# One tile's state sums move to VectorE, and a softplus half and its neighbours change slots in a Mamba scan

## What was changed

Chunk tile 0 joins the tiles whose states VectorE sums, so TensorE's state sums run over three tiles (192 columns) instead of four (256), and the skip term's multiply-add of channel tile 0 goes in three pieces instead of two. VectorE's first step of the second softplus half goes from slot 6 to slot 7 and its second step from slot 7 to slot 8; ScalarE does its part of that half before its decays of slot 6, and the square one slot later. In the first pair (late) these slots are one later, and ScalarE's second-half decays are spread over slots 1 to 5 differently. For the chunks up to the first of the second pair, GpSimd forms all 16 states of g, where ScalarE formed 4 of them before.

```diff
-VECTOR_TILES = [k for k in range(UN) if k // ET >= HC or k % ET]
+VECTOR_TILES = [k for k in range(UN) if k // ET >= HC or k % ET or k == 0]
...
-            ps_y = ps[:, 5, 0:HL]
+            ps_y = ps[:, 5, CH:HL]
...
-            hcp = sb("hc_for_pe", [128, HC, NS, CH])
+            hcp = sb("hc_for_pe", [128, HC - 1, NS, CH])
...
-                            for n in range(NS - GA, NS):
+                            for n in range(NS - GA if q >= NC + 1 else NS, NS):
...
-                            second = [0, 8, 8, 8, 8] if late else [3, 9, 6, 5, 3, 4, 2]
+                            second = [0, 2, 8, 8, 8, 6] if late else [3, 9, 6, 5, 3, 4, 2]
...
                                 log1p_square(n, 0)
+                                softplus_parts(n, 1)
                             if 5 <= k < len(second):
                                 decays(i, 1, sum(second[:k]), sum(second[:k + 1]))
-                            if more and k == 6 + late:
-                                softplus_parts(n, 1)
-                            if more and k == 7 + late:
+                            if more and k == 8 + late:
                                 log1p_square(n, 1)
...
-                        n = slice(b * NS // 2, (b + 1) * NS // 2 - (GA if b and q >= 2 else 0))
+                        n = slice(b * NS // 2, (b + 1) * NS // 2 - (GA if b and q >= NC + 1 else 0))
...
-                            out = hcp[:, c, :, :]
+                            out = hcp[:, c - 1, :, :]
...
-                        skips = i * 3 + 2 + et
+                        skips = i * 4 + 3 + et
...
-                            dve.scalar_tensor_tensor(xb[q][:, et, 0:HL], xb[q][:, et, 0:HL], wo(i, "dp", et), ps_y, ALU.mult, ALU.add).then_inc(s_yd, 1)
+                            dve.scalar_tensor_tensor(xb[q][:, et, CH:HL], xb[q][:, et, CH:HL], wo(i, "dp", et), ps_y, ALU.mult, ALU.add).then_inc(s_yd, 1)
...
-                        at = slice(0 if et else HL, L)
-                        dve.scalar_tensor_tensor(xb[q][:, et, at], xb[q][:, et, at], wo(i, "dp", et), y[p][:, et, at], ALU.mult, ALU.add)\
-                           .then_inc(s_yd, 1)
+                        for at in [slice(0, L)] if et else [slice(0, CH), slice(HL, L)]:
+                            dve.scalar_tensor_tensor(xb[q][:, et, at], xb[q][:, et, at], wo(i, "dp", et), y[p][:, et, at], ALU.mult, ALU.add)\
+                               .then_inc(s_yd, 1)
...
                                 softplus_of_small(n, 0)
-                                softplus_of_large(n, 1)
                             if i and k == 5:
                                 residual(i - 1)
                             if more and k == 7 + late:
+                                softplus_of_large(n, 1)
+                            if more and k == 8 + late:
                                 softplus_of_small(n, 1)
```

## What the kernel has to compute

```python
delta = softplus(einsum('blr,er->ble', delta, dtw) + dtb)
dA = exp(delta[..., None] * -exp(a_log))              # 256 channels x 16 states
mi = delta[..., None] * Bm[:, :, None, :] * xb[..., None]
def scan_fn(carry, inp):
    h, v = carry
    dA_t, mi_t, C_t = inp
    v = 0.6 * v + mi_t
    h = dA_t * h + v
    y_t = einsum('ben,bn->be', h, C_t)                # sum over 16 states
    return ((h, v), y_t)
y = ys + dp * xb
y = y * silu(z)
return einsum('ble,de->bld', y, ow)
```

## The kernel as it stood

| | before |
|---|---|
| time, median of three runs | 1000.41 us (996.9 to 1004.87) |
| the profiled execution: its time, its span | 995.32 us, 993.5 us |
| PE busy in the span | 936.4 us (94%) |
| DVE busy | 729.6 us (73%) |
| ACT busy | 765.7 us (77%) |
| POOL busy | 630.6 us (63%) |
| DVE, PE, ACT, POOL busy in the stretch 300 to 725 us | 401.86, 410.12, 359.92, 375.26 of 425 us |

### Its profile

How to read it: one execution, slowest core, us unless ns; L and a number is a source line. 1 busy time by engine, 2 the same in 40 slices (tenths; PEclk the granted TensorE clock), 3 DMA queues, 4 the chain that set the end, 5 groups by cost and what they waited for, 6 DMA issues and landing times. The chain is left out here.

```text
span 993.5 us, 11187 instructions
## 1 busy us (share of the span) xinstructions
PE 936.4 (94%) x3088; PEld 524.6 (53%) x3088; DVE 729.6 (73%) x972; ACT 765.7 (77%) x1625; POOL 630.6 (63%) x580
## 2 busy tenths in 40 slices
PE   7999999987899999999899998999889599999998
PEld 3447777763344455444444543535334244688886
DVE  4715555554578999999999999999889765345454
ACT  5467888867988887997979979888652247699996
POOL 0073444531577889889898898989889306344443
PEclk9999999998879979899898999998779799999999
DMA  6201041102011122212111112112224130202020
GB/s 218 86 25 61 28 151 39 68 15 79 27 59 45 62 66 73 76 45 85 66 64 65 65 64 65 64 64 76 76 85 164 35 119 1 86 1 96 26 82 12
DMA packets 28126, 66.61 MB, mean 67 GB/s; under 512 B 4928, under 2 KB 5184, under 8 KB 27936
## 3 DMA queue, kind: packets, MB, share of 16 engines
q1 hardware_dynamic: 28064, 65.89, 19.5%
HBM read 63.39 MB, written 2.49 MB: 66 GB/s over the span
## 5 line engine op out<-in xcount | busy, mean ns | idle before, releaser
L1521 DVE TENSOR_TENSOR_SCAN h<-decay,ps_m 128x1024 f32<-128x1024 f32 x128 | 292.5, 2285 | 16.0 <-PE ps_m L1011 9.7
L1011 PE MATMUL ps_m<-g,su 80*128 80x512 f32 x512 | 269.7, 652 | 23.3 <-DVE h L1521 9.6
L1344 POOL TENSOR_TENSOR hc_for_vector<-h,cb 128x1024 f32<-128x1024 f32 x96 | 228.4, 2379 | 14.1 <-DVE u L1436 6.0
L574 POOL TENSOR_TENSOR hidden_low_f<-hidden_f,hidden_high_f 128x512 fp32r<-128x512 f32 x96 | 124.0, 1291 | 159.2 <-ACT hidden_f L523 159.2
L1196 ACT ACTIVATE decay<-w,aneg 128x256 f32<-128x256 f32 x512 | 213.2, 495 | 2.8 <-DVE w L1427 1.8
L1011 PEld LDWEIGHTS ps_m<-g,su 80*128 80x128 f32 x512 | 98.2, 203 | 153.1 <-issue 127.5
L696 DVE TENSOR_TENSOR hidden_low_f<-ps_f,hidden_high_f 128x512 fp32r<-128x512 f32 x96 | 66.4, 691 | 123.1 <-ACT ps_f L520 117.6
L1311 POOL TENSOR_TENSOR g<-xn 64x512 f32<-64x512 f32 (+1 forms) x128 | 109.1, 854 | 31.5 <-DVE xn L1480 23.8
L568 POOL TENSOR_TENSOR w_low_f<-w,w_high_f 128x512 fp32r<-128x512 f32 x32 | 39.5, 1304 | 93.0 <-DVE gates_f L661 93.0
L1344 POOL TENSOR_TENSOR hc_for_pe<-h,cb 128x1024 f32<-128x1024 f32 x32 | 75.4, 2355 | 14.8 <-PE ps_m L1023 8.0
L522 ACT ACTIVATE hidden_high_f<-ps_f,b 128x512 fp32r<-128x512 f32 x96 | 66.4, 692 | 22.2 <-PE ps_f L401 14.5
(11 more groups left out here) (207 smaller groups left out, 1662.2 us busy)
## 6 DMA issues: line engine op xcount, KB each, us to landing
cb<-c_scratch SPq DMA_DIRECT2D x64, 512.0 KB, 3.6
gates_spread_f<-g_scratch SPq DMA_DIRECT2D x64, 256.0 KB, 4.8
w<-in_w SPq DMA_DIRECT2D x32, 256.0 KB, 5.7
x_res<-in_x SPq DMA_DIRECT2D x4, 256.0 KB, 3.7
x_scratch<-x_res SPq DMA_DIRECT2D x4, 256.0 KB, 4.4
w<-in_conv_w SPq DMA_DIRECT2D x1, 1024.0 KB, 8.4
out_x<-a SPq DMA_DIRECT2D x4, 256.0 KB, 4.3
w<-in_w_in SPq DMA_DIRECT2D x1, 674.0 KB, 9.3
```

Of the source, the lines that this page charges most:

```text
L574: pool.tensor_tensor(hl[:, q % RING, :], hf[:, q % RING, :], hh[:, q % RING, :].bitcast(F32), ALU.subtract)\
L1011: mm = pe.matmul(ps[:, 2 * et + b, :], su[c % 2][:, et * 128:(et + 1) * 128], g[c % 2][:, b * NS // 2:(b + 1) * NS // 2, :], start=True, s ...
L1344: pool.tensor_tensor(out, h[un % HR][:, :, :], cb[:, q % CBR, :, :], ALU.mult).then_inc(s_hc, 1)
L1521: dve.tensor_tensor_scan(h[un % HR][:, :, :].rearrange("p n t -> p (n t)"), decay[:, half, et, ch, :, :].rearrange("p n t -> p (n t)"), ps ...
```

## On the chip

Change in run time: -0.65%.

Over 20 runs each, the changed kernel takes 998.0 us (993.41 to 1024.33) against 1004.46 us (996.87 to 1008.96): a ratio of 0.9935, with a 95% interval of 0.9915 to 0.9955, or about 6.5 us off. The longest run, 1024.33 us at a mean granted clock of 0.896, is left out of the ratio. The execution that was profiled is one of the longer ones, 1000.28 us with a span of 998.5 us, while the one of the kernel before, 995.32 us, is shorter than all 20 of its runs here. So the two spans do not show the gain; the traces are read here for what happens inside a pair.

A forecast was written before the change was run, and what follows sets the result against it. VectorE and TensorE, both nearly full, take turns: VectorE sets the pace to slot 8, then waits for TensorE. State sums -6, first pair -2, last pair +1.3, about -7 us: 993.5 us, range 985 to 1003.

The forecast's parts named there:

- the prediction's own terms for them: Softplus move takes away a 1.25 us wait in slot 6 of steady pairs; first pair gains 2 us.
- The first pair: ScalarE hands 28 kernel columns, 9.4 us, to GpSimd and spreads its decays later: put at 2 us gained.
- TensorE's narrower state sums: 32 records a pair lose a quarter of their columns, 2.0 us; about 0.9 us a pair gained, some 6 us.
- VectorE wait for TensorE from slot 9 on: Steady pairs, at the carry addition: waits for TensorE's products, 1.00 us first, 0.2 to 0.3 us later.
- the relief: TensorE saves 2.0 us a pair in state sums, three quarters in slots 9 to 11, where VectorE waits.
- these two cancel: VectorE's added work, about 1.3 us a pair, against the 1.25 us wait in slot 6 that the softplus move removes.
- VectorE's added 1.3 us a pair: A 1.19 us reduction in slot 2 plus an estimated 0.2 us for splitting a multiply-add, where VectorE has no slack.
- the 1.25 us wait: Slot 6 of steady pairs: VectorE stands for ScalarE's second softplus half; moving that half one slot later removes it.
- the last pair: It has no softplus to gain from and pays 1.3 us.
- The strongest case for a slower kernel: TensorE's relief swallowed, GpSimd waiting for VectorE's buffer, 1.3 us paid in eight pairs: about 1010 us; slower by over 1%, 0.10.

The follow-up runs named there:

- the last set: Whole change, change without its tile, and that with narrower sums and no reduction, side by side: 994.7, 989.15 and 983.32 us; kernel before 1002.75 us.

## Review

### Why the prediction was right, and what offset what in it

The forecast was 993.5 us, 7 us less than before; measured were 998.0 us against 1004.46, 6.5 us less. Direction and size held. The mechanism held in part, and that the sum came out within 1 us is in part luck, since terms that were off by several us offset each other.

- The main cause of the gain is the softplus half one slot later, together with the lighter first pair. With these two alone, and the tile as before, the kernel took 989.15 us against 1002.75 (ratio 0.987, interval 0.9837 to 0.9904), and in another set 991.36 against 1000.17 (0.9904); the prediction's own terms for them make about 1.25 x 7 + 2 = 10.8 us, and 13.6 and 8.8 were measured. The softplus move alone took 993.55 us against 1001.73, a ratio of 0.9932 (0.9893 to 0.9971): VectorE's wait of 1.2 to 1.45 us for ScalarE in slot 6 is gone from the trace, in three steady pairs no other wait comes in its place, and these pairs take 62.0 to 62.1 us where 63.6 were usual.
- The first pair was put at 2 us. With its part alone it is 2.9 us shorter in the trace (71.6 against 74.5 us); the kernel then measured 995.08 against 1001.73 us, ratio 0.9936 (0.9902 to 0.9971). What the medians have beyond the 2.9 us is open.
- TensorE's narrower state sums were put at 6 us. Added without the reduction that replaces them, they took the kernel from 989.15 to 983.32 us: 5.8 us by the medians, 3.5 us from the first to the last scan of the two traces. With the changed kernel's sums widened to 256 columns again, 64 of them zeros, the ratio to the kernel before rose from 0.9935 to 1.0019, about 8 us. So the size held, but not the reason. The prediction had VectorE wait for TensorE from slot 9 on in every steady pair, and put the gain there. It had read these waits in one pair whose slots 7 to 9 ran at a clock of 0.71; in two other pairs of the same trace VectorE waits for TensorE nowhere. Pairs with the clock at 1.00 take 62.0 us with wide and narrow sums alike, so there VectorE sets the pace and the relief is worth nothing. In the traces the two kernels differ in the first pair (by 2.5 us) and in pairs whose clock is lowered.
- The step that was mis-sized is "these two cancel": VectorE's added 1.3 us a pair against the 1.25 us wait. (Its two parts, 1.19 and 0.2 us, add up to 1.4.) The added work lengthens slot 2 by 1.3 us as forecast, but most steady pairs by 2.9 us in all, since slot 8 grows by 1.5 us too. The granted clock shows why. In slots 6 to 8 it is 0.61 in such a pair, and 1.00 in the same pair of the kernel without the reduction. At the lower clock TensorE falls behind (four records of its products take 3.78 us instead of 1.88), and VectorE waits 1.21 us for them. Where the clock stayed up, the reduction cost its 1.3 us and no more (63.3 us a pair against 62.0 to 62.4); where it fell without the reduction, in one steady pair of five in each trace, slot 8 took 5.0 us or more as well. So the reduction costs 1.3 us by itself, and the rest comes with a lowered clock, which the traces with it show far more often: in nine of ten steady pairs of two traces of the changed kernel, and in two of five with its sums at full width. In all, VectorE's added work costs 994.7 - 983.32 = 11.4 us, where 1.3 x 8 = 10.4 had been counted. That these are close is luck: the steady pairs pay more than was counted, while the last pair, which was to pay 1.3 us, shows no such cost (62.9 us from its first to its last scan in the changed kernel, 62.8 before).
- Netted, the tile is a loss: 5.6 us of the 13.6 that the other two parts gain in the same set. The strongest case for a slower kernel, about 1010 us, had TensorE's relief swallowed, GpSimd waiting for a buffer at the pair's start, and the 1.3 us paid in every pair. GpSimd's waits came: 0.63 and 0.35 us for VectorE's reduction in the first slots of a steady pair, and TensorE then waits 0.31 us in slot 2 for the decay kernel that GpSimd makes, where without the reduction it does not wait. VectorE is busy for 5.10 of the 5.17 us of that slot, so these waits cost nothing there. The sum stayed far below 1010 us because the relief was not swallowed and the wait in slot 6 was really gone.

Two stretches of 2 us within slots 6 and 7 of a steady pair of the changed kernel show the clock at 0.50, which is 1.2 GHz of 2.4. The Trainium skill says, on the page "TensorE: Matmul & The Clock Gate" under "What's actually happening", that a gate sets TensorE's clock between these two levels by how busy it has been recently. The trace agrees as to the levels (0.50 and 1.00). What sets off the fall is not shown. In that pair the clock falls twice, the first time in slot 3. From the start of slot 2 to the first fall TensorE was busy 7.84 of 8.74 us, and 8.28 of 8.74 in the same stretch without the reduction, where the clock stayed up. But ahead of the second fall, in slot 6, which is the costly one, its records have no gap for 11 us, and in a second trace of the kernel before the clock fell after 14.77 busy of 15.01 us.

### What to carry to other kernels

Two parts of a change that draw on the same slack should be priced together. Here a 1.25 us wait could be removed or filled, not both: alone, the tile measured 1.0025 and cut the wait to 0.24 us; with the wait gone it costs 5.6 us net. A wait that is to be priced should be read in several pairs, each with its granted clock: the waits in slots 9 to 11 stood in one pair at a lowered clock, and not in its neighbours. And in this kernel, with two engines nearly full, work moved from TensorE to VectorE also showed up as a lower clock of TensorE, so the granted clock by stretches belongs beside the busy times.

### What the runs showed of the hardware that was not expected

TensorE's clock fell while TensorE stood near 95% busy over the span: ahead of its first fall in a steady pair of the changed kernel, the longest wait in that pair's records was 0.47 us. And the kernel before, the same program on the same inputs, ran at mean granted clocks from 0.925 to 0.942, with 1009.06 us at the one end and 994.91 to 995.11 us at the other. With the tile on VectorE, most steady pairs had the lowered clock at the same place (0.89 over the pair, 64.9 us). The whole change's six runs of the last set stayed within 993.52 to 996.42 us; in the first set all but one of its 20 runs lay between 993.41 and 1000.28 us.
